# Both matmuls of the low-rank product over all 128 rows of the turned z

### What does this kernel compute?

```python
out = x @ W.T + b                                   # 1024 -> 1024
scores = x @ gate_w.T + gate_b                      # 4 ranks: 8, 16, 32, 64
r = RANKS[argmax(scores)]                           # top 1, its weight is 1
out += (x @ A[:r].T) @ B[:, :r].T                   # low-rank product
```

### What was edited?

The second matmul of each pair, the one with `b_lo`, takes all 128 rows of `z_parts` and of `b_lo` in place of the first 64. Before, it multiplied the high part of z by the low part of B; now it multiplies the high and the low part of z by it, and the sum has one small product more. No instruction is added or removed, no wait is changed, and the data were in place before: both copies of `b_lo` are written at L412, and the wait for L864 stands ahead of all six matmuls already.

```diff
                 for c in (2, 0, 1):
                     w = Z0 if c == 2 else CH
-                    for rows, b in ((P, b_hi), (RMAX, b_lo)):
-                        mm = pe.matmul(lin[c][:, 0:w], z_parts[0:rows], b[0:rows, c * CH:c * CH + w],
+                    for b in (b_hi, b_lo):
+                        mm = pe.matmul(lin[c][:, 0:w], z_parts[:], b[:, c * CH:c * CH + w],
                                        start=False, stop=True, skip_group_check=True)
                     mm.then_inc(lin_done[c], 1)
```

### What did one profiled run look like?

The page is one execution under the profiler, slowest core; times in us unless marked ns, Lnnn a source line. Parts: engine busy times, 40 slices in busy tenths (PEclk is TensorE's granted clock), DMA queues, the critical chain, the costliest instruction groups (busy, mean ns, idle before and its releaser), DMA issues.

```text
span 373.6 us, 7339 instructions
## 1 busy us (share of the span) xinstructions
PE 337.3 (90%) x2861; PEld 313.1 (84%) x2861; DVE 218.0 (58%) x544; ACT 79.3 (21%) x92; POOL 117.4 (31%) x88
## 2 busy tenths in 40 slices
PE   0033989999999999999999999999999999999996
PEld 0011889898989899998989898999989898989994
DVE  7999995576446634685657536665648543331421
ACT  2925234031222222030312222220302020201000
POOL 3749263234222514052502522160504132221300
PEclk9999999999999999999999999999999999999999
DMA  7908918473818182655629190836446371803011
GB/s 267 404 6 230 378 47 300 148 269 90 312 45 306 59 295 98 198 209 164 232 79 328 32 354 11 281 128 232 162 155 254 97 303 40 298 1 114 2 56 56
DMA packets 31625, 65.78 MB, mean 176 GB/s; under 512 B 6520, under 2 KB 7928, under 8 KB 31608
## 3 DMA queue, kind: packets, MB, share of 16 engines
q1 hardware_dynamic: 31608, 65.55, 50.0%
HBM read 56.07 MB, written 8.68 MB: 173 GB/s over the span
## 4 chain that ended last, share of the span: by engine, by line
PE 85%; DVE 12%; issue 1%; DMA 1%; DVEq 0%
PE lin L543 51%; PE conv L524 25%; PE lin L561 8%; DVE x_lo L745 1%; DVE phase L680 1%; DVE w_lo L752 1%; PE k_sum L503 1%; DVE sm_n L758 1%; DVE whole L678 1%; DVE sm_den L757 1%; DVE x_top L727 1%; DMA rate<-rates 1%; DVE ex_p L608 0%; PE z_turned L554 0%; DVE kern L719 0%
## 5 line engine op out<-in xcount | busy, mean ns | idle before, releaser
L543 PE MATMUL lin<-w_hi,y_hi 128*128 128x364 f32 x384 | 128.5, 335 | 0.0
L543 PE MATMUL lin<-w_lo,y_hi 128*128 128x364 f32 x384 | 126.4, 329 | 0.0
L543 PE MATMUL lin<-w_hi,y_lo 128*128 128x364 f32 x384 | 126.2, 329 | 0.0
L524 PE MATMUL conv<-x_hi,toep 128*128 128x256 f16 (+7 forms) x1024 | 102.0, 227 | 6.7 <-DVE x_lo L745 5.5
L524 PE MATMUL conv<-x_lo,toep 128*128 128x256 f16 (+7 forms) x512 | 95.4, 227 | 0.0
L399 POOL TENSOR_TENSOR y_lo<-y,y_hi 128x1024 fp32r<-128x1024 f32 x16 | 38.7, 2420 | 171.2 <-ACT y_hi L451 171.2
L524 PEld LDWEIGHTS conv<-x_hi,toep 128*128 128x128 f16 x1024 | 79.3, 98 | 12.0 <-DVE x_lo L745 6.4
L543 PEld LDWEIGHTS lin<-w_hi,y_hi 128*128 128x128 f32 x384 | 72.1, 188 | 0.4 <-issue 0.2
L543 PEld LDWEIGHTS lin<-w_lo,y_hi 128*128 128x128 f32 x384 | 72.3, 188 | 0.0
L543 PEld LDWEIGHTS lin<-w_hi,y_lo 128*128 128x128 f32 x384 | 72.2, 188 | 0.0
L608 DVE SCALAR_TENSOR_TENSOR y<-conv,unscale,mask 128x256 f32<-128x256 f32 x64 | 27.9, 479 | 47.9 <-PE conv L524 47.8
(11 more groups left out here) (134 smaller groups left out, 258.1 us busy)
## 6 DMA issues: line engine op xcount, KB each, us to landing
toep<-kernels SPq DMA_DIRECT2D x14, 2048.0 KB, 9.3
xc<-x_cols SPq DMA_DIRECT2D x16, 512.0 KB, 4.2
res<-x_rows SPq DMA_DIRECT2D x16, 512.0 KB, 9.3
out<-res SPq DMA_DIRECT2D x15, 512.0 KB, 2.8
toep<-kernels SPq DMA_DIRECT2D x8, 512.0 KB, 9.3
toep<-weights SPq DMA_DIRECT2D x2, 1092.0 KB, 7.1
w_late<-weights SPq DMA_DIRECT2D x2, 1092.0 KB, 10.7
swapped<-wave SPq DMA_DIRECT2D x12, 64.0 KB, 2.4
```

The source lines that it names most:

```text
L524: mm = pe.matmul(conv[h // 2][:, h % 2, d:BLOCKS], toep[:, u, part, h, d * P:(d + 1) * P], x[:, u, h, 0:n], start=(d == 0 and part == 0 an ...
L543: mm = pe.matmul(lin[c][:, 0:CH], first[:, u, k], second[:, k, c * CH:(c + 1) * CH], start=(k == 0 and first is y_hi and second is w_hi), ...
```

### What were the times without the change?

| what | value |
|---|---|
| median of 3 runs | 375.13 us |
| span of the profiled execution | 373.6 us |
| TensorE, matmuls | 337.3 us busy (90%), 2861 matmuls |
| VectorE | 218.0 us busy (58%) |
| GpSimd | 117.4 us busy (31%) |
| ScalarE | 79.3 us busy (21%) |
| DMA | 50.0% of 16 engines' span, 176 GB/s |

### What did the forecast say?

TensorE was taken to bound the kernel (85% of the chain). Savings of 16.0 us in 15 groups and 0.5 in the last, less 0.9 given back, take 15.6 off 375.1: 359.5 us, range 357.5 to 364.0.

### What happened to the run time?

New time over old: 0.960, so faster.

The changed kernel takes 360.6 us (median of 4 runs, 360.2 to 360.9) against 375.4 us of the kernel before on the same chip: a ratio of 0.960, 95% interval 0.959 to 0.961, so 14.8 us less. The forecast was 359.5 us in a range of 357.5 to 364.0. The profiled execution has a span of 358.7 us; before it was 373.6. All lines of the changed kernel lie 26 lower: L561 is L535, L543 is L517, L524 is L498, L864 is L838, L872 is L846, L404 is L378, L719 is L693.

What follows compares the result with a forecast made beforehand.

Steps and rivals of the forecast that it cites:

- The pace: Six low-rank matmuls of a group on TensorE: 0.94 us in place of 2.00, starts 0.137 and 0.167 us apart, 1.06 saved.
- the type of the next load: f16 load before the convolution behind 14 groups: taken to cost nothing; 2.7 us kept for the range if it did.
- The cause: Weight loads in TensorE's low-rank group: late after each change between 128 and 64 rows, six per group; all six go.
- The rival of the shared z_parts: Low-rank group: loads late because all six matmuls read z_parts, not from row count; 375.3 us, no change, chance 0.07.
- The cover of L864: z_parts from VectorE, needed before each group: thin cover with new kernels; steps 2 and 6 lose about 0.45 us each, 0.9 together.
- The matmul behind tile 14: Dense matmul directly behind tile 14's group: its load comes early again, 0.10 us saved once.
- The last group: End of the kernel: VectorE's adds become the slower side, ending about 2.1 us after group start, not 2.64; 0.5 us saved.
- The sum: Whole kernel: 16.0 us from 15 groups and 0.5 from the last, less 0.9 given back: 15.6 us off.
- the 1.5 us that the forecast put around the span: Difference between profile span 373.6 and run median 375.1, taken as untouched: 358.0 us span gives 359.5 us time.
- The clock: Rival on TensorE: denser stream lowers the granted clock and the kernel ends slower, 379.5 us with 20 us affected; chance 0.03.

Runs made afterwards that it cites:

- six at 64 rows: All six low-rank matmuls of a group over 64 rows, against the changed kernel's 128, low part of z left out: 364.5 us, ratio 0.970.
- the reordered one: Changed kernel with VectorE's low part of z (L838) moved ahead of taking new kernels: 359.0 us, against 360.6 us for the changed kernel beside it.

### Why the prediction held, and where it missed

*The pace.* "The group takes 0.94 us, and 2.00 - 0.94 = 1.06 us is saved": it takes 0.94, and the starts are the 0.137 and 0.167 us of the working. The interval between groups falls by 1.07 us. That the type of the next load costs nothing held too; the 2.7 us kept for it were not needed.

*The cause.* The pattern of row counts is shown by five runs beside the two kernels: equal rows of either size run at full pace, two changes cost 0.3 to 0.4 us, six cost 1.07, in the low-rank group or out of it. The rival of the shared z_parts falls with the changed kernel itself, where six loads of z_parts follow each other early, and with the dense matmul. It also bears on the rule of the Trainium skill that the prediction weighed (TensorE: Matmul & The Clock Gate, Part 3, that a weight load overlaps matmuls in flight only when the row group differs): full height behind full height is early, 0.14 to 0.17 us before its matmul, and full height behind 64 rows, or 64 behind full height, is late. So this case's rows do not agree with the rule for loads over the same rows; loads over rows wholly apart from those of the matmul ahead were not tried. The rows fit another statement: the Trainium skill (TensorEngine Tiling, Available Configurations and Key Properties) says that changing the tiling mode drains TensorE, and lists 64-row and 32-row tiles as modes of their own. The price of 0.20 us for a change between f32 matmuls, the same for 64 and 32 rows, agrees with that; the drain itself no row shows, nor the mode that a matmul ran in.

*The cover of L864.* "Steps 2 and 6 lose about 0.45 us each" was right in the sum and wrong in the places. Step 2 lost 0.85 us (its interval fell by 21.18 - 20.97 = 0.21 us, where 1.06 was to be had), step 6 nothing. The step that failed is the one that moves the whole chain of store, load and bias add by VectorE's adds alone. In step 2 something else held SP's queue as well. SP's rows of the changed kernel, and the VectorE row that holds it:

```profile
67.77 1.28 DVE L661 TENSOR_TENSOR wave<-wave,phase 128x512 f32<-128x512 f32 x1
67.88 0.34 SPq L274 DMA_DIRECT2D out<-res  x1
69.08 0.53 SPq L263 DMA_DIRECT2D swapped<-wave  x1
```

SP waits for the wave (L661) before it may send it and then load res. The wave took 1.28 us, 0.73 of them beside a bias add of GpSimd, in place of 0.84 with 0.29 beside it (in the later steps it has none beside it and takes 0.68). The res of step 2 was issued at 72.71, 0.15 us earlier than before (72.86), where TensorE was 1.07 us earlier (its convolution starts at 66.90 and 67.97). Of the 0.85 us, 0.32 come from VectorE's later adds, as the forecast had it, 0.44 from the wave and 0.16 from the issues behind it, and the load landing sooner gave 0.07 back. In step 6 the load was issued 0.3 us later by TensorE's clock, near what was forecast (150.87, 4.66 us after the convolution; 155.01 and 4.34 before). But it landed sooner: the bias add that waits for it starts 9.53 us after that issue, where it was 10.34. The bias add of step 6 in the kernel before:

```profile
165.35 2.39 POOL L404 TENSOR_TENSOR res<-res,bias_all 128x1024 f32<-128x1024 f32 x1 [3.68 <-DMA res<-x_rows]
```

and in the changed one:

```profile
160.40 2.39 POOL L378 TENSOR_TENSOR res<-res,bias_all 128x1024 f32<-128x1024 f32 x1 [3.20 <-DMA res<-x_rows]
```

The forecast took the time from issue to landing as fixed, and it moves by more than the 0.5 us in question: in step 2 the bias add starts 10.22 us after the issue in the changed kernel, 9.48 with one dense matmul at 64 rows (where the wave takes 1.25 us too, and TensorE does not wait) and 11.13 with six at 64 rows. Why it moves stays open. In the second profile of the changed kernel, taken beside the reordered one, the intervals that end with the groups of steps 4 and 12 were 19.87 and 19.92 us, where the first profile has 19.71 for both. So the cover is thin in every such step, and which one loses differs from one execution to the next. That the 0.85 us lost here lies so near the 0.9 of the forecast is luck.

*The matmul behind tile 14.* "0.10 us once", so 1.16 us with the group; the interval fell by 14.21 - 13.31 = 0.90. The new wait for VectorE's add took the rest. I had the adds as the slower side in the last group and did not look at who waits for them in the one place where no convolution stands between. That it is this wait is read from the rows and the code and was not tried.

*The last group.* "The last group gives 0.5 us": between the two profiles it gave nothing. VectorE's adds end as worked out (353.58 + 1.35 = 354.93, 1.9 us after the group's start, where 2.1 was said), but the three stores came closer together, and the term left out what they cost each other. From the group's start to the end of the span it is 5.7 and 6.3 us in the two profiles with six changes (the kernel before, b_lo over 32 rows) and 5.1 to 5.8 in the four with full height and whole stores, so two single profiles can neither bear out nor refute a term of 0.5 us.

*The sum.* 13 ordinary intervals gave 13.80 us, step 2 0.21, tile 14 0.90, the end nothing: 14.9 us of span. The forecast had 15.6, and the 0.7 us between are the end (0.5) and tile 14 (0.26). The time was 1.1 us above the forecast's 359.5: the 1.5 us that the forecast put around the span set the span of one execution against the median of the runs, and in the profiled run of the changed kernel they are 360.49 - 358.7 = 1.8. *The clock* stayed: 0.998 before and after. The second window of the earlier trace rows is not the one after the last matmul, as the prediction has it: 82 matmuls lie in it. Taken apart, 365.00 to 369.90 is at 1.00 and 369.90 to 374.00 at 0.74, so its conclusion holds.

### What carries over to other kernels?

Where a matmul uses fewer rows than those around it, look at the starts and at where its weight load lies: here each change of the row count between f32 matmuls cost 0.20 us, more than the 0.17 us of a matmul. Filling the rows with copies that were there already took all of it away, putting matmuls of equal height together most of it. Count the changes, not the small matmuls. And when the bound engine gets faster by a microsecond per step, go through everything with less slack than that: one order on VectorE gave 1.4 us more.

### What did the hardware show that was not expected?

- The price of a change doesn't depend on the rows (64 or 32: 20.33 us for the interval both times), and a change into the f16 convolution costs 0.09 us where one between f32 matmuls costs 0.20.
- A VectorE operation on two columns (L719, later L693) takes from 0.16 us to 2.3 us; in step 2 it ends with GpSimd's bias add, in the kernel before, the changed and the reordered one (85.55, 85.35 and 85.56 us, against bias adds that end at 85.54, 85.33 and 85.53). In all ten profiles, each one that starts 0.2 us or more before the end of a bias add ends within 0.03 us of it. With no operation of GpSimd beside it, it takes 0.16 us: with block 2 alone at 64 rows it runs from 83.47 to 83.63, and the bias add starts at 83.73. That GpSimd holds it up is read from these rows; why, they do not show.
